# Selective scan of a decoder: the series product behind the C product, a capped exponential one slot later, row norms as exp(-ln/2)

## The edit

The GpSimd's first series product of an item moves from slot 19, where it stood ahead of the C product of that slot, to slot 20, behind it. ScalarE's second pair of operations of the capped exponential moves from slot 19 to slot 20. The norm of an item is now exp(-0.5 ln(mean + eps)), both on ScalarE, instead of a square root there and a reciprocal on VectorE, so the automatic load of the root's table, the preload behind it and VectorE's `inverse` go. In the part ahead of the steps, where the layer norms still take a root, three preloads of the table of Exp and Ln are added.

```diff
-                if w in (19, 26):
+                if w in (20, 26):
                     series(j, w // 26)
                 if w in (20, 28):
                     linear(j, w // 28)
...
-                act.activation(rms[:], ss[:], ACT.Sqrt, bias=epsc[:, 0:1], scale=1.0 / D).then_inc(d_ss, 1)
-                act.preload_act_table_set("natural_log_exp_and_others")
+                own.link(act.activation(ss[:], ss[:], ACT.Ln, bias=epsc[:, 0:1], scale=1.0 / D))
+                act.activation(rms[:], ss[:], ACT.Exp, scale=-0.5).then_inc(d_ss, 1)
 
             def norm(j):
                 b = j % B
-                act.wait_ge(d_rms, j + 1)
+                act.wait_ge(d_ss, j + 1)
...
-                    if w == 16 + 3 * hf:
+                    if w == 16 + 4 * hf:
                         act.wait_ge(sh_ev, turn(i, f"dt{2 * hf + 1}") + 1)
...
             act.preload_act_table_set("natural_log_exp_and_others")
             ln(0, 2)
+            act.preload_act_table_set("natural_log_exp_and_others")
...
                     ln(1, 2)
+                    act.preload_act_table_set("natural_log_exp_and_others")
...
                     ln(3, 2, std_e[0], mv_e[0])
+                    act.preload_act_table_set("natural_log_exp_and_others")
...
-            def inverse(j):
-
-                v.wait_ge(d_ss, j + 1)
-                v.reciprocal(rms[:], rms[:]).then_inc(d_rms, 1)
-
...
             normed(0)
-            inverse(0)
...
-            inverse(1)
...
                     step(N_WIDE * i + w // 2)
-                    if w == 8 and i + 2 < N_ITEM:
-                        inverse(i + 2)
```

More of the change, by code:

```diff
@@ L439, in decoder @@
         sh_ps, sh_ev = sem("sh_ps"), sem("sh_ev")
-        d_ss, d_rms = sem("d_ss"), sem("d_rms")
+        d_ss = sem("d_ss")
         d_dg, d_hn, d_xc, d_sz, d_r0, d_r1, d_bc = (sem("d_dg"), sem("d_hn"), sem("d_xc"), sem("d_sz"),
```

## The program it belongs to

```python
for i in range(4):                                   # layers
    h = x * rsqrt(mean(x * x, -1) + 1e-5) * norm_w[i]
    xi, z = split(einsum('bld,ed->ble', h, W_in[i]), 2)          # 512 + 512 channels
    xc = silu(conv_b[i] + causal conv of xi over 4 positions)
    delta, Bm, Cm = split(einsum('bld,ed->ble', xc, W_x[i]), [64, 80])
    delta = softplus(einsum('blr,dr->bld', delta, W_dt[i]) + b_dt[i])
    deltaA = exp(delta[..., None] * -exp(A_log[i]))              # 16 states
    BX = (delta * xc)[..., None] * Bm[:, :, None, :]
    hs = scan over the 512 positions: h = deltaA * h + BX
    y = einsum('bldn,bln->bld', hs, Cm) + D[i] * xc
    x = x + einsum('bld,ed->ble', y * silu(z), W_out[i])
```

## Baseline

| | |
|---|---|
| measured, median of 3 | 4236.67 us |
| the profiled execution | 4237.43 us |
| its span | 4235.8 us |
| mean granted TensorE clock | 0.893 |
| PE busy (share of the span) | 3346.9 us (79%) |
| DVE busy | 2953.0 us (70%) |
| ACT busy | 2392.5 us (56%) |
| POOL busy | 2310.8 us (55%) |
| the scan L2188, 256 times | 1131.2 us, 4419 ns each |
| BX L2181, 256 times | 587.7 us, 2296 ns each |
| C product L882, 256 times | 1160.4 us, 4533 ns each |

### One profiled run, no edit

One profiled execution on the slowest core, in us unless ns is written; L12 is line 12 of the kernel. 1 busy time (PEld: TensorE's weight loads), 2 busy tenths in 40 slices (PEclk: granted clock), 3 DMA queues, 4 the chain that ended last, 5 costly groups with the idle time before them and its releaser, 6 DMA issues.

```text
span 4235.8 us, 49656 instructions
## 1 busy us (share of the span) xinstructions
PE 3346.9 (79%) x16576; PEld 1679.1 (40%) x16584; DVE 2953.0 (70%) x3490; ACT 2392.5 (56%) x4561; POOL 2310.8 (55%) x1015
## 2 busy tenths in 40 slices
PE   7979989889869997576777777777777775698796
PEld 3444444444459996222222222222222221345453
DVE  3575557556641112599998999999999999575757
ACT  3465455545622222777777777777777774162443
POOL 2354345435520003488988888888988888250130
PEclk9999999999979998788888889888888886799998
DMA  6000000000068885565655566556555556000000
GB/s 238 21 6 11 21 16 2 21 16 11 1 250 314 316 319 189 117 147 133 144 129 126 135 144 153 131 137 151 134 137 132 130 129 179 33 7 15 11 1 10
DMA packets 153397, 457.15 MB, mean 108 GB/s; under 512 B 19056, under 2 KB 65008, under 8 KB 131024
## 3 DMA queue, kind: packets, MB, share of 16 engines
q1 hardware_dynamic: 148224, 440.81, 37.8%
q0 software_dynamic: 4944, 13.51, 0.9%
HBM read 371.54 MB, written 82.71 MB: 107 GB/s over the span
## 4 chain that ended last, share of the span: by engine, by line
PE 28%; issue 23%; POOL 21%; DVE 16%; ACT 10%; SPq 2%; DMA 1%; POOLq 0%; DVEq 0%; ACTq 0%
POOL AR L769 11%; DVE AR L2188 7%; PE PS L1551 6%; POOL AR L882 5%; DVE PS L2181 3%; PE PS L1561 3%; PE PS L1611 3%; PE PS L1351 3%; ACT AR L1204 3%; PE PS L1359 2%; PE PS L1392 2%; PE PS L1379 2%; PE PS L1675 1%; POOL AR L839 1%; PE PS L1649 1%
## 5 line engine op out<-in xcount | busy, mean ns | idle before, releaser
L882 POOL TENSOR_TENSOR AR<-AR 128x2048 f32<-128x2048 f32 x256 | 1160.4, 4533 | 144.7 <-DVE AR L2188 144.7
L2188 DVE TENSOR_TENSOR_SCAN AR<-AR,PS 128x2048 f32<-128x2048 f32 x256 | 1131.2, 4419 | 44.5 <-ACT AR L1204 37.4
L769 POOL TENSOR_TENSOR AR<-AR,rden 128x1024 f32<-128x1024 f32 x320 | 603.0, 1893 | 874.9 <-DVE rden L1901 807.9
L1204 ACT ACTIVATE AR<-AR,mcol 128x511 f32<-128x511 f32 x1024 | 673.2, 709 | 1.8
L2181 DVE TENSOR_TENSOR PS<-AR,PS 128x2048 f32<-128x2048 f32 x256 | 587.7, 2296 | 108.9 <-PE PS L1661 57.9
L1675 PE MATMUL PS<-AR,upper 128*32 128x512 f32 x2048 | 335.8, 733 | 265.2 <-POOL AR L882 264.1
L1392 PE MATMUL PS<-ident,AR 128*128 128x128 f32 x2560 | 350.4, 280 | 88.5 <-POOL AR L769 54.1
L1392 PEld LDWEIGHTS PS<-ident,AR 128*128 128x128 f32 x2560 | 276.7, 142 | 317.1 <-POOL AR L769 200.8
L957 ACT ACTIVATE AR<-PS 128x512 f32<-128x512 f32 x320 | 189.7, 593 | 264.6 <-PE PS L1392 263.5
L1579 PE MATMUL PS<-AR 128*128 128x512 f32 x512 | 284.3, 685 | 45.5 <-ACT AR L1118 26.5
L1379 PE MATMUL PS<-AR 32*128 32x512 f32 (+1 forms) x1280 | 295.3, 653 | 20.9 <-ACT e L950 10.9
(11 more groups left out here) (284 smaller groups left out, 5090.7 us busy)
## 6 DMA issues: line engine op xcount, KB each, us to landing
AR<-in_xw SPq DMA_DIRECT2D x39, 3072.0 KB, 10.4
AR<-mid_dl SPq DMA_DIRECT2D x256, 256.0 KB, 5.4
AR<-mid_du SPq DMA_DIRECT2D x256, 256.0 KB, 6.3
AR<-mid_cs SPq DMA_DIRECT2D x256, 256.0 KB, 3.0
mid_xs<-AR SPq DMA_DIRECT2D x32, 512.0 KB, 7.8
mid_cs<-AR SPq DMA_DIRECT2D x16, 1024.0 KB, 12.8
mid_dl<-AR SPq DMA_DIRECT2D x32, 512.0 KB, 2.8
mid_du<-AR SPq DMA_DIRECT2D x32, 512.0 KB, 4.9
```

Source lines behind the costliest of these rows:

```text
L769: pool.tensor_tensor(probs[:, i % 4], probs[:, i % 4], rden[:, i % 4, :].rearrange("p (q o) -> p q o", o=1).to_broadcast([P, 2, 512]), ALU ...
L882: pool.tensor_tensor(m_H[:, D % 3], m_H[:, D % 3], m_cb[:, D % 2:D % 2 + 1, :].to_broadcast([P, 4, 512]), ALU.mult).then_inc(d_hc, 1)
L1204: ins = act.activation(m_H[:, D % 3, g, 1:512], m_dlr[:, G % 2, g, 1:512], ACT.Exp, scale=mcol[:, i // B, at:at + 1])
L2188: v.tensor_tensor_scan(H, H, PS[:, 2:6, :].rearrange("p g s -> p (g s)"), 0.0, ALU.mult, ALU.add).then_inc(d_scan, 1)
```

## Measured

Run time went down by 1.3%.

| | before | after |
|---|---|---|
| median of 4 runs | 4236.15 us (4235.01 to 4237.41) | 4182.16 us (4181.52 to 4185.02) |
| ratio | | 0.987, 95% interval 0.9856 to 0.9884 |
| span of the profiled execution | 4235.8 us | 4180.4 us |
| mean granted TensorE clock | 0.893 | 0.898 |
| ahead of the first scan | 1756.8 us | 1750.8 us |

The change made the kernel 54 us faster, and the steps of the scan alone gained 54.6 us. The stretch ahead of them gained 6.0 us and the one behind them lost 5.2 us, which nearly cancel.

The account below looks back on a forecast made before the run. VectorE was taken to set the pace in the scan steps, with only its idle time to win. Series order 45 us, norm 21 us and reciprocals 2 us made 68 us at most; 50 us kept gave 4186 us, range 4158 to 4216.

Parts of the forecast that it names:

- The series product holds up the C product: Step 9: C product starts 7.5 us late behind the series product; VectorE waits for the spread of B; 45 us.
- GpSimd still stays some 4 us ahead: With the C product first, GpSimd does series and linear before the next one, so VectorE's 2.83 us wait in step 12 goes.
- the rival: Later capped pair delays deltaA of step 11, series plus linear step 10's C product; about 4250 us; slower by over 0.2%: 0.04.
- Two table loads of 1.28 us ahead of an eviction: Slot 4: removing them ends delays of TensorE's eviction and VectorE's output product; 1.5 us for each of 14 items, 21 us.
- Reciprocals, 2 us: The norm's reciprocals leave VectorE, counted as 2 us of gain.
- 68 us at most: Upper bound of the gain; part returns as waits for deltaA or at the turn of items, 50 us kept.
- The C product of step 9 could start as soon as the scan ends: In step 9 the C product starts 7.5 us later than it could, held behind the series product.
- The later capped pair could hold up deltaA of step 11: Part of the way to the other side: ScalarE's later capped pair delays deltaA of step 11, 1 to 2 us per item.

## Afterwards

### Why the prediction was right, and where it missed

The forecast was 4186 us, the time 4182.16 us. The main cause of the gain is the order on GpSimd: with the series product alone moved behind the C product, the kernel took 4205.06 us against 4237.03 us. The rest is the norm: alone it took the kernel to 4214.20 us. "Steps" below is the stretch from the first to the last scan.

- *The series product holds up the C product, this holds up TensorE, and that VectorE, which waits for TensorE's spread of B; 3 us in each of 15 items, 45 us.* Right. The total of that wait fell from 57.9 to 13.3 us, by 44.6 us. In step 12, where the forecast placed it, it was 51.0 us in 15 items, 3.4 us each, and is gone; 9.3 us of it came back at the same wait one step later. By itself the move shortened the steps by 36.5 us, since the wait for deltaA grew.
- *With the C product first, GpSimd still stays some 4 us ahead; or, as the rival had it, series plus linear back to back hold up the C product of step 10.* The rival's step took place, at a smaller price than its 1 to 2 us in an item. In an item read in the kernel after, the C product of step 10 starts 2.8 us behind the end of its scan, right behind series and linear, and TensorE waits 3.46 us for it. In the same item VectorE then waits 0.98 us for the spread of B in step 13. Over all items that wait grew from 1.9 to 11.2 us.
- *Two table loads of 1.28 us ahead of an eviction delay the output product that VectorE waits for; 21 us.* Right in cause and size. Inside the steps the wait fell from 23.8 to 1.6 us, by 22.2 us. The prediction took it for about 28 us in all, since it counted a wait of 3.8 us that stands behind the last step. Two such loads put back in the same slot, with the new norm kept, made 4204.23 us. The same two loads two slots later, in idle time of ScalarE, made 4183.99 us. So their place ahead of the eviction cost the time, not the 36 us that they add to ScalarE's work.
- *Reciprocals, 2 us.* With the reciprocal kept on VectorE the kernel took 4186.91 us (4182.48 to 4190.74), which doesn't separate 2 us from nothing.
- *68 us at most, and part comes back as waits for deltaA or at the turn of items; 50 us stay.* The kind was right: the wait for deltaA grew from 37.4 to 50.3 us. The size was a little high: the steps gained 54.6 us, so 13 us came back and not 18. The places are step 10, from 18.0 to 23.0 us over all items, and step 13, from 7.6 to 17.6 us. With the series product moved alone it was step 13 that grew (to 19.3 us), with the norm alone it was mostly step 10 (to 21.9 us). At the turn of items nothing was lost: the wait for the spread of B in step 1 of an item fell from 4.3 to 2.0 us over all items.
- *The C product of step 9 could start as soon as the scan ends.* Not quite. It now starts 2.0 us behind the scan, 1.20 us of it a wait for the row of C that a DMA brings. These waits came to 26 us in 15 cases on GpSimd. What they cost the kernel is not shown.
- *The later capped pair could hold up deltaA of step 11.* It did not: in step 11 VectorE waits for no deltaA. With the pair back in slot 19 the kernel took 4186.03 us, its waits nearly the same: in both places it runs ahead of the last exponentials of step 11. This part of the change does nothing that the runs tell apart from nothing.
- *Not foreseen:* the first scan comes 6.0 us earlier, at 1750.8 us. It came at 1755.9 and 1756.8 us in the two kernels with the root, and at 1748.3 to 1753.6 us in the six with the new norm. So the gain goes with the norm, but its size is uncertain by some 3 us.
- *Not foreseen either:* the part behind the last scan takes 5.2 us longer. This goes with the series product: the part took 615.5 and 615.1 us in the two kernels that have it in slot 19, and 620.6 to 620.7 us in all six that have it in slot 20. In that part VectorE's and ScalarE's busy times are the same, and TensorE is busy 499.0 us where it was 492.9 us, at a mean granted clock of 0.90 and not 0.91. The clock is the likely reason, but no run isolates it, nor why the move would change it.

The Trainium skill ("ScalarE: Activation LUTs", section "Table sets: the hidden batching unit") says that Ln and Exp share the set natural_log_exp_and_others while Exp and the root lie in different sets; the trace agrees, since the norm as exp(-ln/2) shows no table load around it and the root showed two. The section "What ACT_TABLE_LOAD costs" of that page of the Trainium skill gives 1283 ns for a load and about 1380 ns of drain with it. The load of 1283 ns is what all traces here show, but not the drain: in the kernel before, the last read of the sums ended at 2244.06, and the two loads and the root of 0.30 us were through at 2246.97, 2.9 us in all. By that page of the Trainium skill two loads with two drains and the root would be an estimated 5.6 us. Here the measurement decides.

### What to carry to other kernels

On an engine that works in order, an instruction that waits should stand behind the one that is ready and that others need; here moving one of GpSimd's instructions behind another was worth 32 us, though VectorE set the pace and not GpSimd. What a table load costs is read from what stands right behind it: 28 loads cost 22 us, by the medians, ahead of an eviction for which TensorE waits, and about 2 us in a slot where ScalarE idles. To forecast such a change, add up the waits of the pacing engine that it ends, and keep back a part for the next wait in line; here it was about a fifth, 12.9 us of 66.8 us.

### What the runs showed of the hardware

Two table loads in a row take 1283 ns each and end 0.01 us before the next instruction starts (loads at 2226.10 and 2227.39, the next activation at 2228.68, in the kernel with the loads in slot 4), so that no drain beside them shows. In the kernel after, a Ln on 128x4 took 0.30 us, as long as the root before it had, and the Exp behind it 0.20 us.
